# Graph stack kernel: order of vector work in layer zero's edge pass, and where clears, tables and the scan tail stand

## What was changed

In slot j = 5 of each group, the collecting of a unit's sums and the weighing of another unit's rows move from behind the chain of maxima to its front; both engines' other orders stay. The 19 clears of two scratch tables move from ScalarE's queue in the prologue to GpSimd's queue in the first stage. Five small vectors of layer one are loaded in the first stage and not at the start of the merging stage. The table stage takes one or two steps beside each item (14 in 9 items) and not two. At the scan's tail the last gate rows load earlier, the edge pass is flushed ahead of the last projections, and their four results get buffers of their own.

```diff
             chain.dma(sp, *copies)
-            clears = 0
-            chain.wait(act)
-            for first in own_firsts:
-                wide = first.rearrange("(p r) h -> p (r h)", p=P)
-                for c0 in range(0, wide.shape[1], AW):
-                    c1 = min(c0 + AW, wide.shape[1])
-                    act.dma_start(wide[:, c0:c1], zeros[:, 0:c1 - c0]).then_inc(cleared, 16)
-                    clears += 1
             settle()
+        clears = sum(-(-OWN // P * n // AW) for n in (L * H, H))
...
             # SegmentPass.dve_slot
+                if j == 5:
+                    self.behind(self.collect, self.COLLECT, i, v, edge)
+                    self.behind(self.weigh, self.WEIGH, i, v, edge)
                 if j == 5 and live:
                     self.take_ends(i, g)
                     self.carry(i, g)
...
                     self.find_drop(i, g)
-                self.behind(self.collect, self.COLLECT, i, v, edge)
+                if j != 5:
+                    self.behind(self.collect, self.COLLECT, i, v, edge)
...
-                self.behind(self.weigh, self.WEIGH, i, v, edge)
+                if j != 5:
+                    self.behind(self.weigh, self.WEIGH, i, v, edge)
...
             # first stage
+        for v, given in ((side_vecs[n], a[f"L1_gnn_{n}"]) for n in sides):
+            act.dma_start(v[:, :], given.rearrange("(c p) -> p c", p=P), allow_slow_non_contiguous=True).then_inc(weights_in, 16)
+            weights += 1
...
             def clear_sums():
+                for first in own_firsts:
+                    wide = first.rearrange("(p r) h -> p (r h)", p=P)
+                    for c0 in range(0, wide.shape[1], AW):
+                        c1 = min(c0 + AW, wide.shape[1])
+                        yield pool.dma_start(wide[:, c0:c1], zeros[:, 0:c1 - c0]).then_inc(cleared, 16)
                 for t in range(T + 1):
                     yield pool.dma_start(summed[t * P:(t + 1) * P, :], zeros[:, :]).then_inc(emptied, 16)
...
             # table stage
-                for _ in range(2):
+                for _ in range(2 if n % 9 in (0, 2, 4, 6, 8) else 1):
                     next(beside, None)
...
             # tail of the scan
+            sp.wait_ge(s_gated, 4 * NG + 2)
+            sp.dma_start(z_s[:, :], gate_rows[:, 1, NP:NP + TS]).then_inc(s_z, 16)
             for b in range(AHEAD):
                 sp.wait_ge(s_bc[b], 16 * (NG * K // AHEAD + 1))
-            sp.wait_ge(s_gated, 4 * NG + 2)
-            sp.dma_start(z_s[:, :], gate_rows[:, 1, NP:NP + TS]).then_inc(s_z, 16)
             finish_sum(NG * MR, 2 * NG, 1)
             copy_sum(2 * NG)
-            pe.wait_ge(s_gated, 4 * NG + 4)
             for w in range(2):
                 gate(NG, 2 * NG, w, 1)
+            edges.flush()
+            pe.wait_ge(s_gated, 4 * NG + 4)
+            spare = [o_s[:, :, :]] + [v[0:ROW, b, 0:2 * D].rearrange("p (b d) -> p b d", d=D) for v, b in ((inp, 0), (inp, 1), (hs, 0))]
             for w in range(2):
                 for n in range(4):
-                    project(4 * NG + 2 * w, w, n, 0)
+                    e = 4 * NG + 2 * w
+                    project(e, w, n, 0)
                     if n % 2:
-                        evict(4 * NG + 2 * w, n)
-                        keep_rows(NG, 4 * NG + 2 * w, w, n)
+                        kept = spare[2 * w + n // 2]
+                        act.wait_ge(s_o, e + n // 2 + 2)
+                        if kept is spare[0]:
+                            act.wait_ge(s_kept, 16 * (4 * NG + 1))
+                        act.activation(kept, o_ps, ACT.Copy).then_inc(s_turned, 1)
+                        row = NG * TS + w * (4 * ROW) + n // 2 * (2 * ROW)
+                        sp.wait_ge(s_turned, e + n // 2 + 2)
+                        sp.dma_start(sorted_y[row:row + 2 * ROW, :].rearrange("(b p) d -> p b d", p=ROW), kept).then_inc(s_kept, 16)
...
         # merging stage
-        sides = ("ln_local_g", "ln_local_b", "ln_global_g", "ln_global_b")
-        vecs = {}
+        vecs = dict(side_vecs)
...
-        for n in sides:
-            vecs[n] = lsb(f"v_{n}", [P, 2])
-            act.dma_start(vecs[n][:, :], a[f"L1_gnn_{n}"].rearrange("(c p) -> p c", p=P), allow_slow_non_contiguous=True
-                          ).then_inc(weights_here, 16)
...
-        fb = lsb("fb", [P, 2 * D // P])
-        act.dma_start(fb[:, :], a["L1_gnn_ff1_b"].rearrange("(c p) -> p c", p=P), allow_slow_non_contiguous=True
-                      ).then_inc(weights_here, 16)
-        all_loaded = 16 * (len(names) + len(sides) + 5)
+        fb = vecs["ff1_b"]
+        all_loaded = 16 * (len(names) + 4)
```

More of the change, by code:

```diff
@@ L408, in rank_nodes @@
                 tri_low = lsb("tri_low", [P, P])
-                one, zero = lsb("one", [P, 1], BF16), lsb("zero", [P, P], BF16)
+                one = lsb("one", [P, 1], BF16)
                 parts = lsb("parts", [P, T, 6])
@@ L414, in rank_nodes @@
                 sp.dma_start(keys[:, :], key_row.partition_broadcast(P)).then_inc(key_in, 16)
-                chain.apart((dve, lambda: dve.memset(one[:, :], 1.0)), (dve, lambda: dve.memset(zero[:, :], 0.0)),
+                chain.apart((dve, lambda: dve.memset(one[:, :], 1.0)),
                             (dve, lambda: dve.memset(parts[:, :, :], 0.0)),
                             (dve, lambda: dve.tensor_scalar(tri_low[:, :], iota[:, :], lane[:, 0:1], None, ALU.is_lt)))
-                chain.step(pe, lambda: pe.matmul(later_ps, zero[:, :], zero[:, 0:T], start=True, stop=False, skip_group_check=True))
+                chain.step(pe, lambda: pe.matmul(later_ps, zeros[:, 0:P], zeros[:, 0:T], start=True, stop=False, skip_group_check=True))
                 chain.wait(dve)
@@ L1177, in begin, with flush @@
                         slot(0, v, "first")
+            def flush(self):
+                for v in range(self.STORE):
+                    for slot in (self.act_slot, self.dve_slot, self.pe_slot, self.sp_slot):
+                        slot(self.ROUNDS, v, "last")
             def end(self, top):
                 n = self.ROUNDS
-                for v in range(self.STORE):
-                    for slot in (self.act_slot, self.dve_slot, self.pe_slot, self.sp_slot):
-                        slot(n, v, "last")
                 dve.wait_ge(self.s_neg, n * self.GROUPS)
@@ L1520, in run @@
                 nc.all_engine_barrier()
+        sides = ("ln_local_g", "ln_local_b", "ln_global_g", "ln_global_b", "ff1_b")
+        side_vecs = {n: sb(f"v_{n}", [P, a[f"L1_gnn_{n}"].shape[0] // P]) for n in sides}
         scored0 = ExitStack()
```

## The computation

```python
for l in range(N_LAYERS):                                    # 3
    h = (features - mu) * rsqrt(var + BN_EPS) * bn_gamma[l] + bn_beta[l]
    ft = einsum('nc,hcd->hnd', h, W[l])
    s = leaky_relu(a1[:, edge_dst] + a2[:, edge_src], 0.01)
    alpha = _segment_softmax(s, edge_dst, N)                 # maxima by target node
    msg = alpha[..., None] * ft[:, edge_src]
    accum = vmap(segment_sum)(msg)                           # by target node
    out = out + acts[l](accum + res)
```

```python
    perm = jnp.argsort(deg + deg_noise, stable=True)
    y = _mamba(x[perm], ...)                                 # scan along the sorted nodes
    h_attn = _layer_norm(x + y[inv], ln_global_g, ln_global_b)
    gate = sigmoid(h_local @ wl.T + h_attn @ wg.T)
    h = gate * h_local + (1.0 - gate) * h_attn
    ff = relu(h @ ff1_w.T + ff1_b) @ ff2_w.T + ff2_b
    return _layer_norm(h + ff, ln2_g, ln2_b)
```

## The kernel as it stood

| | |
|---|---|
| Time, median of 3 runs | 7553.96 us (7552.7 to 7565.87) |
| The profiled execution | 7538.81 us, span 7537.0 us |
| TensorE matmuls busy | 5291.3 us (70%) |
| VectorE busy | 5347.6 us (71%) |
| ScalarE busy | 3290.1 us (44%) |
| GpSimd busy | 4329.7 us (57%) |
| Mean granted clock of TensorE | 0.866 of full speed |

### Its profile

The page is one execution under the profiler, slowest core; times in us unless marked ns, Lnnn a source line. Parts: engine busy times, 40 slices in busy tenths (PEclk is TensorE's granted clock), DMA queues, the critical chain, the costliest instruction groups (busy, mean ns, idle before and its releaser), DMA issues. The chain is left out here.

```text
span 7537.0 us, 93661 instructions
## 1 busy us (share of the span) xinstructions
PE 5291.3 (70%) x19936; PEld 3387.9 (45%) x19936; DVE 5347.6 (71%) x11558; ACT 3290.1 (44%) x11052; POOL 4329.7 (57%) x4197
## 2 busy tenths in 40 slices
PE   4656878888888834647777776687666665666665
PEld 4623444444444423224444443465444444444544
DVE  7667678888888864358999997576666665555554
ACT  1123556666666622669899897454000000000000
POOL 2150066655666436027777777433777775777776
PEclk9978989999999965779999998798787887788787
DMA  6113288888888855248999998523666666666666
GB/s 202 19 63 108 109 287 281 277 281 273 279 275 279 244 201 188 92 163 311 321 326 325 322 323 253 145 88 98 231 230 234 228 233 185 215 222 222 223 219 190
DMA packets 557348, 1651.02 MB, mean 219 GB/s; under 512 B 135727, under 2 KB 249019, under 8 KB 528106
## 3 DMA queue, kind: packets, MB, share of 16 engines
q0 software_dynamic: 230192, 816.00, 35.7%
q1 hardware_dynamic: 291372, 799.55, 29.4%
q10 hardware_dynamic: 35372, 30.97, 1.4%
HBM read 1171.96 MB, written 701.99 MB: 249 GB/s over the span
## 5 line engine op out<-in xcount | busy, mean ns | idle before, releaser
L1270 POOL DMA_INDIRECT rows_e<-hidden,unit_src x1760 | 1676.0, 952 | 589.5 <-issue 510.6
L625 POOL DMA_INDIRECT rows_e<-table,unit_src x928 | 1023.6, 1103 | 845.7 <-PE acc_e L830 460.1
L1007 POOL DMA_INDIRECT rows_e<-table,unit_src x928 | 1072.3, 1156 | 362.4 <-issue 270.5
L819 ACT ACTIVATE rows_e<-rows_e 128x64 f32<-128x64 f32 x4640 | 1118.9, 333 | 1.9
L1379 PE MATMUL acc_e<-rows_e,same 128*128 128x256 f32 x1760 | 622.4, 500 | 457.2 <-DMA rows_e<-hidden,unit_src 433.4
L1091 ACT ACTIVATE rows_e<-rows_e 128x64 f32<-128x64 f32 x3712 | 920.0, 333 | 3.8
L1379 PE MATMUL acc_e<-rows_e,links 128*128 128x256 f32 x1760 | 613.4, 494 | 397.9 <-DMA rows_e<-hidden,unit_src 362.6
L1298 DVE SCALAR_TENSOR_TENSOR sums_e<-sums_e,unit_keep,acc_e 128x256 f32<-128x256 f32 x1024 | 486.4, 475 | 536.2 <-PE acc_e L1379 535.0
L830 PE MATMUL acc_e<-rows_e,unit_w 128*128 128x512 f32 (+1 forms) x1856 | 705.8, 527 | 143.7 <-DVE rows_e L812 101.8
L1423 ACT ACTIVATE turned_f<-turn_f 128x512 f32<-128x512 f32 x98 | 58.5, 597 | 1660.4 <-PE turn_f L1395 1660.4
L1379 PEld LDWEIGHTS acc_e<-rows_e,same 128*128 128x128 f32 x1760 | 418.6, 253 | 621.4 <-DMA rows_e<-hidden,unit_src 488.4
(11 more groups left out here) (517 smaller groups left out, 9720.2 us busy)
## 6 DMA issues: line engine op xcount, KB each, us to landing
staged<-sums_e SPq DMA_DIRECT2D x220, 1024.0 KB, 4.6
bc<-bc_rows SPq DMA_DIRECT2D x228, 896.0 KB
summed<-sums_e SPq DMA_DIRECT2D x464, 390.0 KB
summed<-sums_e SPq DMA_DIRECT2D x464, 130.5 KB
rows_e<-table,unit_src POOLq DMA_INDIRECT x1856, 5.2
hots<-hot_e SPq DMA_DIRECT2D x116, 256.0 KB, 4.9
hots<-unit_w SPq DMA_DIRECT2D x116, 256.0 KB, 4.9
rows_e<-hidden,unit_src POOLq DMA_INDIRECT x1760, 3.2
```

The lines of the kernel that those rows point to most:

```text
L625: pool.indirect_dma_start(self.rows[:, v, e, :], None, table, bass.IndirectOffsetOnAxis(unit_src[:, u, e:e + 1], 0)).then_inc(self.landed[ ...
L819: last = act.activation(r, r, ACT.Copy, scale=self.rows[:, v, e, self.WIDTH + h:self.WIDTH + h + 1])
L1007: pool.indirect_dma_start(self.rows[:, v, e, :], None, self.tab, bass.IndirectOffsetOnAxis(unit_src[:, u, e:e + 1], 0)).then_inc(self.land ...
L1270: pool.indirect_dma_start(self.rows[:, v, :], None, hidden[p], bass.IndirectOffsetOnAxis(index[:, u:u + 1], 0)).then_inc(self.landed[v // ...
```

## Measured

New time over old: 0.9932, so faster.

| | before | changed |
|---|---|---|
| Median of the timed runs | 7559.91 us (7552.7 to 7566.74) | 7505.2 us (7491.33 to 7509.88) |
| Ratio, 95% interval | | 0.9932 [0.9915, 0.9949] |
| The profiled execution | 7538.81 us, span 7537.0 | 7507.59 us, span 7505.6 |

The changed kernel is faster by 0.68%, 51 us, with an interval of 39 to 64 us.

A forecast was written before the change was run, and what follows sets the result against it. Each stage has its own limit, layer zero's edge pass being a loop through gathers and TensorE's sums. Terms 23 - 17 - 42 - 5 - 7 = -48 us take 7553.96 to 7506 us, range 7478 to 7541.

The forecast's parts named there:

- Table stage: Table stage: 31 items running alone some 54 us after the ranking fit beside it; 42 of the 54 us gained.
- Clears: Prologue: its barrier comes behind 16.78 us of issuing clears on ScalarE's queue, which go; 17 us gained.
- New order in the edge pass: Layer zero's edge pass: the seventh sum starts some 0.4 us later in each of 58 groups, about 23 us lost.
- The path from that sum to the next group: Edge pass: seventh sum delays eighth, then gathers, then the rows VectorE awaits at a group's start; 0.4 us a group.
- Scan tail: Scan's tail: the gate that waited 8.40 us for its rows, and the flush under it, give about 5 us.
- Merging stage: Merging stage: the wait of 6.90 us for the last small vector goes, about 7 us gained.
- The way to end slower: Edge pass: TensorE's clock stays low longer after the unbroken wait, 1.7 us a group, 100 us in all; slower 0.07.

## Looking back

### Why the prediction was right, and which of its terms were off

The forecast was 7506 us, 48 us less than the time then known; measured were 7505.2 us, and a second comparison of the same two kernels gave 40 us less (30 to 51). That the first came within 1 us of the forecast is luck: its interval alone is 25 us wide, and some terms missed in ways that cancelled. The main cause of the gain is the table stage: fewer steps of the ranking beside each table item, and so no items left to run alone behind it. That edit alone, made to the kernel before, took 40 us (0.9947 of the time). The other parts about cancel: the clears moved alone took 14 us, the new order alone cost 27, and the scan's tail, read from traces and not run alone, gave some 10.

- **Table stage, forecast -42, measured -41 in the trace and -40 alone.** Right in size, and the items did fit beside the ranking. The 31 items that took 53.6 us behind the ranking moved beside it; TensorE's busy share there rose from 78 to 86%, and the ranking's stretch grew by 13.5 us, near the 12 us that the forecast had held back because TensorE would grow nearly full. That reason isn't shown. VectorE's own work stayed, and what changed is mainly one wait for TensorE's transposes, 13.28 and not 4.30 us; part of it takes the place of an earlier wait of 6.64 us for the keys. Counted from the end of VectorE's work ahead of both waits, the ranking ended 241.9 and not 235.1 us later, so in this pair of traces 6.8 us went to the items beside it.
- **Clears, forecast -17, measured -17.7 at the counting's start.** Right. The barrier waited for ScalarE to issue 19 transfers, 16.78 us in the profile before. With the clears alone moved to GpSimd's queue, the edge pass started 16.8 us earlier and the kernel took 14 us less (8 to 22). The Trainium skill, "DMA: Bandwidth & Descriptors", section "Rules for kernel authors", says that spreading transfers over issuing engines brings no bandwidth and only saves the issuing sequencer's time; the trace agrees with the second half, as what was saved is about the 16.78 us of issuing, and no run here tests the first.
- **New order in the edge pass, forecast +23, measured +20 in the trace and +27 (17 to 36) alone.** Right in sign, although the change is named for this part, and near in size partly by luck. (The pass takes 29.1 us a group on average; the 30.1 us of the forecast, which enter no term, fit a group with a slow seventh sum.) With the old order put back into the changed kernel the pass went from 1678.2 to 1657.7 us. The forecast let the seventh sum of every group start 0.4 us later, behind the small transposes that wait for the end of the chain of maxima. Its own figures give 0.15 us: a drop near 2014.05 and 0.49 us of transposes make 2014.54, against 2014.39 before. The sum starts 0.18 us later on average (13.01 and not 12.83 us after the group's start). The rest goes with the clock: in 36 of 57 groups and not 30 the seventh sum takes over 4 us, at a granted clock that falls toward 0.57, after a wait of 2.5 us with hardly a matmul. By an estimate from these rows, six such groups more, at some 1.6 us each (a median of 30.0 us a group, against 28.4), are about 10 us, and 0.18 us in each of 57 groups are another 10.
- **The path from that sum to the next group was another one.** The forecast let the delay pass through the eighth sum and the gathers to the landing of rows that VectorE waits for at a group's start. That wait hardly grew (34.5 and 36.0 us in the whole pass, of which 21.5 and 21.2 stand ahead of the first group). What grew are VectorE's direct waits, for TensorE's sums from 82.1 to 98.9 us and for ScalarE's part of the rows from 30.2 to 38.9. VectorE waited when it collected the seventh sum in just those groups in which that sum took over 4 us.
- **What the forecast left out of that loop.** With the transposes moved behind the seventh sum, this sum started 11.8 us after its group's start and ran at full clock, and the pass still grew, to 1714 us: VectorE waited 0.98 us for the transposes, and the eighth sum took 4.5 us at the lower clock. So the loop runs through TensorE's queue and VectorE's chain at once; taking one wait away moved it to the other engine. Why the clock falls in one group and not in the next stays open: in the changed kernel the wait ahead of the seventh sum is 2.4 to 2.5 us in either kind of group.
- **Scan tail, forecast -5, measured -10.3: a mis-sized term.** With the last gate rows loaded earlier, their load and the flush of the edge pass ran under each other; VectorE's wait for these rows fell only from 8.40 to 6.59 us. The last projections followed the flush's sums at once and took 1.98 us for eight matmuls, at a granted clock of 1.00; before, they followed 6.28 us without a matmul, and three of four took 3.75, at a clock of 0.58 over their stretch. The forecast kept the slow ones, and the size varies: in four traces with the old tail it took 39.4 to 42.3 us, in four with the new one 31.3 to 32.0.
- **Merging stage, forecast -7, measured -1.0: a mis-sized term.** The forecast took the whole 6.90 us wait for the small vector as gained. Behind it stood the load of a large weight matrix, which now ends the wait, of 13.11 us. The two errors in tail and merge cancelled.
- **The way to end slower.** A lower clock in every group of the pass, priced at 100 us, did come, but in six groups more, at about 10 us by the estimate above.

### What to carry to other kernels

Work that one engine finishes earlier is worth something only if the next engine's queue can take it up: look what stands ahead of it there, and what that waits for, before moving it. When a stage runs two streams side by side, set their ratio so that both end together; here that was worth 40 us, more than any other edit. A wait that is taken away should be priced by the second-last thing that it waits for, not by its own length.

### What the runs showed of the hardware

The same load of a small vector (2 KB) took 5.22 us of ScalarE's queue right behind four weight matrices in the kernel before, and 0.61 us in the first stage of the changed one:

```profile
4800.97 5.22 ACTq L2539 DMA_DIRECT2D fb<-in_L_gnn_ff_b  x1
```

```profile
34.82 0.61 ACTq L1558 DMA_DIRECT2D v_ff_b<-in_L_gnn_ff_b  x1
```

The vector scans, whose loop no edit touched, took 1347.0 us in the first trace of the changed kernel and 1367.7 us in the second (3377.3 to 4745.0), and between 1347 and 1372 us in all traces. Two single traces of kernels this long can therefore not be compared by their spans where the difference is 0.4%. A single stage is not exempt: from the first table matmul to the edge pass went 594.7 us in the kernel before and 605.4 us with the new order alone, an edit that doesn't touch this stage. So a part of a few us needs several traces, or a run by itself.
